# Gated attention and feed-forward kernel: new order of ScalarE's copies, GpSimd's additions and the weight sums

## The edit

In the feed-forward blocks, ScalarE copies p5 to `gate2_sb` first and to `hid_sb[1]` second, and the two first parts of the hidden tiles stand apart. GpSimd adds u2 to `gate2_sb` between the two second parts; each of its two additions waits for the copy that it needs. The scales of the feed-forward are worked out in PSUM by VectorE, ahead of the s4 sums, and applied by ScalarE. Weight sums s3 are cut into pieces of at most 512 columns, and some of GpSimd's weight sums stand between its two operations on a tile of probabilities. The residual of a tile stands behind the scores in every period, and the transfers of the maxima stand in other places of their queue. Places that only declare names or count semaphores are left out.

```diff
@@ -290,6 +290,9 @@
             return (bank(2), down_ps(DUO - 1))[n]
         silu2_ps = bank(7)
+        maxima_ps = psum[:, 2560:2564]
+        bound_ps, scale_ps, inv_ps = (psum[:, 2564 + 4 * i:2567 + 4 * i] for i in range(3))
+        hidden_ps = psum[:, 2576:2577]
         b12_ps = psum[:, 2048 + HALF:2048 + 2 * HALF]
         below_ps = psum[:, 2560:2560 + 2 * HALF]
...
@@ -571,24 +576,23 @@
             load_piece(1, wait=False)
             transpose_rows(2)
             for t in range(NT):
-                if t >= 1:
-                    transpose_probabilities(t - 1)
                 if t == NT - 2:
                     sp.wait_ge(tensor_max, 6)
                     sp.dma_start(gathered[0:1, :].rearrange("a (p k) -> a p k", k=4), tens_max[:, 4:8]) \
                         .then_inc(max_gathered, 16)
+                if t >= 1:
+                    transpose_probabilities(t - 1)
                 if t > NT - TPB:
                     for s in range(2):
                         transpose_duo_rows(t - 1 - (NT - TPB), s)
-                if t == NT - 1:
-                    sp.wait_ge(max_known, 1)
-                    sp.dma_start(all_max[:, 4:8], worst.unsqueeze(1).to_broadcast([1, P, 4])).then_inc(max_spread, 16)
                 for n in PIECES_OF_PERIOD.get(t, ()):
                     if n + 2 < PIECES:
                         load_piece(n + 2)
                 if t + LAG < NT:
                     transpose_rows(t + LAG)
+            sp.wait_ge(max_known, 1)
+            sp.dma_start(all_max[:, 4:8], worst.unsqueeze(1).to_broadcast([1, P, 4])).then_inc(max_spread, 16)
             transpose_probabilities(NT - 1)
             for s in range(2):
                 transpose_duo_rows(TPB - 1, s)
@@ -694,6 +698,7 @@
                 nc.gpsimd.tensor_tensor(by_head(ex[m]), by_head(ex[m]),
                                         row_inv[:, m, :].unsqueeze(2).to_broadcast([P, H, L]), ALU.mult) \
                     .then_inc(probs_ready, 1)
+                weight_sums_while_cast(i)
                 second_part_of_probabilities(i, m)
             def second_part_of_duo_rows(n):
@@ -704,34 +709,39 @@
                         pool.wait_ge(x2_loaded[1], 16 * n)
                     nc.gpsimd.tensor_tensor(lo_rows(a, b), rows, hi_rows(a, b), ALU.subtract).then_inc(x2_lo_ready, 1)
-            weight_sum_steps = [0]
+            s1_parts, s2_parts = segments(s1_of, a21, a22), segments(s2_of, s1_of, a11)
+            s3_parts = segments(a21, a11, a21, 512)
             def sum_of_weights(parts, op):
                 for out, in0, in1 in parts:
                     nc.gpsimd.tensor_tensor(out, in0, in1, op).then_inc(weight_sums, 1)
-                    weight_sum_steps[0] += 1
-
-            def weight_sums_of_period(t):
-
-                s1_parts, s2_parts = segments(s1_of, a21, a22), segments(s2_of, s1_of, a11)
-                s3_parts = segments(a21, a11, a21)
+
+            def weight_sums_while_cast(t):
+
+                if t == 10:
+                    pool.wait_ge(piece_cast, PPW + 5)
+                    sum_of_weights(s1_parts[2:3], ALU.add)
+                elif t == 13:
+                    sum_of_weights(s2_parts[3:4], ALU.subtract)
+                elif t >= 14:
+                    sum_of_weights(s3_parts[t - 14:t - 13], ALU.subtract)
+
+            def weight_sums_after(t):
+
                 if t == 9:
                     pool.wait_ge(piece_cast, PPW + 4)
-                    sum_of_weights(s1_parts[0:3], ALU.add)
+                    sum_of_weights(s1_parts[0:2], ALU.add)
                 elif t == 10:
-                    pool.wait_ge(piece_cast, PPW + 5)
                     sum_of_weights(s1_parts[3:4], ALU.add)
                 elif t == 12:
-                    pool.wait_ge(weight_sums, 4)
+                    pool.wait_ge(weight_sums, S1_POOL)
                     pool.wait_ge(s1_rest, 2)
                     sum_of_weights(s2_parts[2:3], ALU.subtract)
                 elif t == 13:
-                    sum_of_weights(s2_parts[3:], ALU.subtract)
-                elif t == 14:
-                    sum_of_weights(s3_parts[0:1], ALU.subtract)
+                    sum_of_weights(s2_parts[4:], ALU.subtract)
                 elif t == 15:
-                    sum_of_weights(s3_parts[1:], ALU.subtract)
+                    sum_of_weights(s3_parts[2:], ALU.subtract)
             normalisation(X, 0, TPB)
             second_part_of_rows(0, 0)
...
@@ -788,25 +798,28 @@
                     nc.gpsimd.tensor_tensor(w_lo(m, r), w_tmp[:, 0:w], w_hi(m, r), ALU.subtract) \
                         .then_inc(piece_split, 1)
-            def second_parts_of_hidden(n):
-                for d in range(2):
-                    pool.wait_ge(h_hi_ready[d], n + 1)
-                    nc.gpsimd.tensor_tensor(h_part(d, 1, n % JCH), hid_sb[d][n % 2], h_part(d, 0, n % JCH),
-                                            ALU.subtract).then_inc(h_lo_ready[d], 1)
+            def second_part_of_hidden(d, n):
+                pool.wait_ge(h_hi_ready[d], n + 1)
+                nc.gpsimd.tensor_tensor(h_part(d, 1, n % JCH), hid_sb[d][n % 2], h_part(d, 0, n % JCH),
+                                        ALU.subtract).then_inc(h_lo_ready[d], 1)
             def duo(p):
                 for j in range(JCH):
                     n = p * JCH + j
+                    if j:
+                        second_part_of_hidden(0, n - 1)
                     pool.wait_ge(u2_ready, n + 1)
-                    pool.wait_ge(p5_copied_again, n + 1)
+                    pool.wait_ge(p5_copied, n + 1)
                     nc.gpsimd.tensor_tensor(gate2_sb, gate2_sb, u2_sb, ALU.add).then_inc(gate2_begun, 1)
                     if j:
-                        second_parts_of_hidden(n - 1)
+                        second_part_of_hidden(1, n - 1)
                     pool.wait_ge(u3_ready, n + 1)
+                    pool.wait_ge(p5_copied_again, n + 1)
                     nc.gpsimd.tensor_tensor(hid_sb[1][n % 2], hid_sb[1][n % 2], u3_sb, ALU.add).then_inc(up2_ready, 1)
                     if p == 0 and 2 <= j < 4 + NEWTONS:
                         normalisation(X1, DUO, DUO, [j - 2])
-                second_parts_of_hidden(p * JCH + JCH - 1)
+                for d in range(2):
+                    second_part_of_hidden(d, p * JCH + JCH - 1)
             duo(0)
             for i in range(TPB):
@@ -975,11 +988,16 @@
             act.wait_ge(tanh_ready, 2)
             nc.scalar.activation(s1("t_silu"), s1("tanh_f"), ACT.Silu)
-
-            def first_parts_of_hidden(n):
-                for d in range(2):
-                    act.wait_ge(hidden_ready[d], n + 1)
-                    nc.scalar.activation(h_part(d, 0, n % JCH), hid_sb[d][n % 2], ACT.Copy).then_inc(h_hi_ready[d], 1)
+            act.wait_ge(max_spread, 16)
+            act.wait_ge(t_ready, TPB)
+            nc.scalar.activation(maxima_ps, all_max[:, 4:8], ACT.Copy).then_inc(maxima_copied, 1)
+            for k, (factors, name) in enumerate(((sg, "gate_k"), (su, "up_k"), (down_row, "down_k"))):
+                act.wait_ge(factors_ready, k + 1)
+                nc.scalar.activation(factors[:, :], factors[:, :], ACT.Copy, scale=s1(name)).then_inc(ffn_scales_ready, 1)
+
+            def first_part_of_hidden(d, n):
+                act.wait_ge(hidden_ready[d], n + 1)
+                nc.scalar.activation(h_part(d, 0, n % JCH), hid_sb[d][n % 2], ACT.Copy).then_inc(h_hi_ready[d], 1)
             def duo(p):
                 for j in range(JCH):
@@ -989,15 +1007,19 @@
                         act.wait_ge(gate1_ready, n)
                     nc.scalar.activation(p1_sb, p1_ps, ACT.Copy).then_inc(p1_copied, 1)
                     if j:
-                        first_parts_of_hidden(n - 1)
+                        first_part_of_hidden(0, n - 1)
                     act.wait_ge(p5_filled, n + 1)
+                    if n:
+                        act.wait_ge(silu_ready[1], n)
+                    nc.scalar.activation(gate2_sb, p5_ps, ACT.Copy).then_inc(p5_copied, 1)
+                    if j:
+                        first_part_of_hidden(1, n - 1)
+                    act.wait_ge(p2_filled, n + 1)
                     if n >= 2:
                         act.wait_ge(h_lo_ready[1], n - 1)
-                    nc.scalar.activation(hid_sb[1][n % 2], p5_ps, ACT.Copy).then_inc(p5_copied, 1)
-                    act.wait_ge(p2_filled, n + 1)
-                    nc.scalar.activation(gate2_sb, p5_ps, ACT.Copy).then_inc(p5_copied_again, 1)
+                    nc.scalar.activation(hid_sb[1][n % 2], p5_ps, ACT.Copy).then_inc(p5_copied_again, 1)
                     if n == 0:
-                        act.wait_ge(ffn_scales_ready, 1)
+                        act.wait_ge(ffn_scales_ready, 3)
                     act.wait_ge(gate1_ready, n + 1)
                     nc.scalar.activation(gate1_sb, gate1_sb, ACT.Silu, scale=sg[:, j:j + 1]).then_inc(silu_ready[0], 1)
```

(57 more changed lines are left out.)

## What the kernel has to compute

```python
def setup_inputs(...):   # shapes: x (4, 512, 512) f32, ctx (4, 64, 128) f32
    ...
    # wq_gate, wq_up (1408, 512) and wq_down (512, 1408): int32 from 0 to 63
    # s_gate, s_up (1408), s_down (512): f32

def attention(hidden_q, kv_c, Wq, w_kc_q, w_kc_kv, W_qr, W_kr, Wo):   # 16 heads
    q_hk = (hidden_q @ Wq.T).reshape(b, s, H, K)
    q_big = einsum('bshk,hkq->bshq', q_hk, w_kc_q)
    kv_rope = kv_c * cos[None] + rotate_half(kv_c) * sin[None]
    q_r = einsum('bshq,hqr->bhsr', q_big, W_qr)
    k_r = einsum('bld,hdr->bhlr', kv_rope, W_kr)
    attn = softmax(einsum('bhsr,bhlr->bhsl', q_r, k_r), axis=-1)
    ctx_lat = einsum('bhsd,hkd->bshk', einsum('bhsl,bld->bhsd', attn, kv_rope), w_kc_kv)
    return ctx_lat.reshape(b, s, H * K) @ Wo.T

def qlinear(x, wq, scale):
    return einsum('bsd,hd->bsh', x, (wq - 128.0) * scale[:, None])

def ffn(x, ...):
    gate = silu(qlinear(x, wq_gate, s_gate))
    up = qlinear(x, wq_up, s_up)
    return qlinear(gate * up, wq_down, s_down)

x = x + tanh(g_xattn[0]) * attention(layernorm(x), ctx, ...)
x = x + tanh(g_ffn[0]) * ffn(layernorm(x), ...)
```

## Where the time went without the edit

| | |
|---|---|
| time, median of 3 | 506.51 us (505.26 to 508.33) |
| the profiled execution's own time | 507.3 us |
| its span | 505.5 us |
| TensorE busy | 470.8 us (93%), 2202 matmuls |
| VectorE busy | 332.5 us (66%) |
| ScalarE busy | 258.0 us (51%) |
| GpSimd busy | 253.0 us (50%) |
| granted TensorE clock, mean | 0.983 |

### One profiled run, no edit

The page is one execution under the profiler, slowest core; times in us unless marked ns, Lnnn a source line. Parts: engine busy times, 40 slices in busy tenths (PEclk is TensorE's granted clock), DMA queues, the critical chain, the costliest instruction groups (busy, mean ns, idle before and its releaser), DMA issues.

```text
span 505.5 us, 6384 instructions
## 1 busy us (share of the span) xinstructions
PE 470.8 (93%) x2202; PEld 221.8 (44%) x2202; DVE 332.5 (66%) x507; ACT 258.0 (51%) x347; POOL 253.0 (50%) x273
## 2 busy tenths in 40 slices
PE   8979999899999999999969999896999998986997
PEld 5624488344444444444324433332444443332444
DVE  1766898746898777788898666664545656565223
ACT  3677968325574465576605555566443655554000
POOL 0000004368775568878854687657352656757000
PEclk9999999999999999999989999997999999998899
DMA  8993033935677965787660000000883000000111
GB/s 281 422 381 128 12 95 101 292 64 99 130 167 160 228 134 114 179 167 142 116 117 3 0 1 1 0 2 27 185 148 99 1 0 0 2 1 1 41 62 64
DMA packets 89903, 52.65 MB, mean 104 GB/s; under 512 B 81552, under 2 KB 82064, under 8 KB 88464
## 3 DMA queue, kind: packets, MB, share of 16 engines
q1 hardware_dynamic: 89584, 52.10, 39.9%
q10 hardware_dynamic: 288, 0.16, 0.2%
HBM read 28.13 MB, written 4.19 MB: 64 GB/s over the span
## 4 chain that ended last, share of the span: by engine, by line
PE 48%; POOL 24%; ACT 11%; DMA 5%; issue 4%; DVE 4%; SPq 2%; POOLq 0%; ACTq 0%; DVEq 0%
PE psum L1619 14%; PE psum L1570 13%; PE psum L1555 11%; POOL v_region L794 7%; POOL work L802 5%; POOL work L806 5%; PE psum L1517 4%; PE psum L1590 4%; DMA v_region<-in_wo 3%; DVE work L1360 3%; ACT g_region L829 2%; POOL g_region L794 2%; ACT work L996 2%; ACT work L998 2%; PE psum L1467 1%
## 5 line engine op out<-in xcount | busy, mean ns | idle before, releaser
L1590 PE MATMUL psum<-v_region,g_region 128*128 128x512 f16 x544 | 126.3, 380 | 7.8 <-DVE work L1368 6.0
L1570 PE MATMUL psum<-v_region,work 128*128 (+1 forms) x384 | 86.6, 383 | 4.5 <-DMA work<-spare 3.3
L1590 PEld LDWEIGHTS psum<-v_region,g_region 128*128 128x128 f16 x544 | 50.3, 98 | 80.8 <-DVE work L1368 10.8
L1555 PE MATMUL psum<-g_region,work 128*128 (+1 forms) x360 | 80.2, 379 | 2.7 <-DVE row_inv L1222 1.5
L802 POOL TENSOR_TENSOR work<-work 128x512 f32<-128x512 f32 x22 | 27.9, 1269 | 66.5 <-ACT work L998 57.3
L1570 PEld LDWEIGHTS psum<-v_region,work 128*128 128x128 f16 x384 | 37.8, 99 | 51.2 <-DMA work<-spare 3.7
L1619 PE MATMUL psum<-g_region,v_region 128*128 128x512 f16 (+1 forms) x246 | 56.9, 363 | 0.0
L1555 PEld LDWEIGHTS psum<-g_region,work 128*128 128x128 f16 x360 | 35.0, 98 | 45.8 <-issue 2.4
L1619 PE MATMUL psum<-g_region 128*128 128x512 f16 x128 | 40.2, 423 | 8.3 <-POOL v_region L794 8.3
L688 POOL TENSOR_TENSOR spare<-work,spare 128x1024 f16<-128x1024 f32 x16 | 34.1, 2131 | 19.9 <-ACT spare L903 19.9
L1386 DVE TENSOR_TENSOR psum<-psum,down_row 128x512 f32<-128x512 f32 x15 | 10.5, 700 | 43.4 <-PE psum L1619 43.4
(11 more groups left out here) (149 smaller groups left out, 806.3 us busy)
## 6 DMA issues: line engine op xcount, KB each, us to landing
work<-in_wffn SPq DMA_DIRECT2D x15, 512.0 KB, 4.7
x_res<-in_wq SPq DMA_DIRECT2D x4, 1024.0 KB, 16.0
out<-spare SPq DMA_DIRECT2D x15, 256.0 KB, 2.0
g_region<-in_wkcq SPq DMA_DIRECT2D x4, 768.0 KB, 15.6
v_region<-in_wo SPq DMA_DIRECT2D x3, 1024.0 KB, 14.2
x_res<-in_x SPq DMA_DIRECT2D x3, 1024.0 KB, 5.2
g_region<-in_wqr SPq DMA_DIRECT2D x4, 384.0 KB, 14.3
g_region<-in_wkckv SPq DMA_DIRECT2D x1, 1024.0 KB, 6.5
```

The lines of the kernel that those rows point to most:

```text
L1555: last = nc.tensor.matmul(scores_ps(k)[:, n * 512:(n + 1) * 512], xt[:, m, sx, c, :], g_at(sy, c, b, n), start=c == 0 and sx + sy == 0, st ...
L1570: last = nc.tensor.matmul(out_ps(k), pt[:, m, sx, q, :], v_at(q, sy, b), start=q == 0 and sx + sy == 0, stop=q == PAIRS - 1 and sx == 1)
L1590: last = nc.tensor.matmul(ps, blocks(w, c), operand(o, sx, c), start=begin and c == 0 and (sx, w) == terms[0], stop=end and c == 1 and (sx ...
```

## Timing with the edit

The edit saved 5.6% of the run time.

| | before | after |
|---|---|---|
| time, median | 507.06 us | 478.49 us (477.13 to 479.62) |
| after / before | | 0.9438, 95% interval 0.9396 to 0.948 |
| span of the profiled execution | 505.5 us | 477.8 us |
| first feed-forward matmul | 264.76 us | 264.35 us |
| first duo, blocks and down products | 118.58 us | 105.27 us |

The account below looks back on a forecast made before the run. It took TensorE, at 6.15 us per feed-forward period, to set the pace once GpSimd's 7.31 us ring was cut: 506.5 - 20 (two duos) - 2 (end of attention) = 484.5 us, between 478 and 492 us.

Parts of the forecast that it names:

- The ring: Feed-forward blocks: the round of waits from one L1360 to the next falls from 7.31 us to about 5.2 us.
- TensorE's block: Feed-forward blocks: 28 matmuls need 6.15 us and set the period, saving 1.15 us in nine periods, 10.4 us per duo.
- The end of a duo: Last second part and down products: no further gain there, so about 10 us per whole duo, 20 us for two.
- The rival: Feed-forward periods: denser TensorE gets clock 0.75, period 8.2 us, kernel about 525 us; slower by over 0.5%: chance 0.04.
- the 7 of the clock strip: Profile page's slice marked 7, cited as an example of a denser TensorE being granted less clock.
- The end of attention: Ahead of the duos: moving GpSimd's 2.12 us weight sum shortens TensorE's 3.25 us transpose wait, about 2 us gained.
- VectorE's last sums of weight blocks (s4): Sums moved behind the scales, where GpSimd should be idle; counted as nothing.

## Looking back

### Why the prediction was right in the main, and short at the end of a duo

**The main cause.** The forecast was 484.5 us, between 478 and 492 us; the measured 478.49 us lies inside that by only 0.5 us. Before, each feed-forward block took 7.31 us because of a ring: GpSimd's first addition, both low parts of the hidden tiles (2.2 us), its second addition, VectorE's product, ScalarE's cast and two copies, and again the first addition. TensorE needs 6.04 us for a block's 28 matmuls. The change takes one low part and part of ScalarE's work off the ring. With the new order alone in the old kernel, the time fell from 507.79 to 481.91 us (ratio 0.9469); with everything but the new order it was 506.34 us (0.9956), so the order gave 26 to 27 of the 28.6 us.

**The ring, forecast as falling from 7.31 us to 5.2 us, below TensorE: right in that it fell below.** The 308 matmuls of each duo's blocks ran in 66.48 and 66.64 us without a gap. The 5.2 us themselves cannot be read, as TensorE now sets the pace. The two halves of the order, put alone into the old kernel, gave periods of 6.25 and 6.19 us, beside 6.3 and 6.2 us by the durations round the ring; these kernels took 483.55 and 483.4 us, so either half gives nearly the whole gain.

**TensorE's block, forecast at 6.15 us: a little long.** It took 6.04 us. Blocks and stalls together gave 21.5 us in the two duos where I had 20: the blocks' matmuls went from 73.2 and 73.1 us to 66.5 and 66.6 us (13.2 us), and the stalls behind them, twice 4.13 us, went away (8.3 us).

**The end of a duo, forecast as giving nothing more ("about 10 us, not more"): this term was mis-sized.** I took TensorE's restart after the last stall, at 346.76 us, as a point behind which nothing changes. But the rows behind it were slow. TensorE had stalled for 1.29 and 2.84 us, and then ran from 346.76 to 352.00 us at a granted clock of 0.54, and in the second duo from 465.20 to 470.50 us at 0.50. In all, its down products took 40.8 and 41.4 us with the stalls taken off (337.98 to 382.94 us and 456.45 to 501.98 us, less 4.13 us each), against 37.99 and 38.06 us in the changed kernel. That is 6.2 us in two duos which no term of the sum held. About 5.2 of them are the clock: the 156 and 178 matmuls behind the stalls took 36.18 and 36.74 us, and 33.84 and 33.91 us where ScalarE's copies alone had the new order and the clock stayed at 1.00. The remaining 1 us lies at the edges of the stalls and was not taken apart. With the 6.2 us, and 0.4 us less for a longer gap between the duos, the two duos gave 27.3 us in the traces and not 20. The numbers were in front of me: 156 matmuls in 36.18 us are 0.232 us each, against 0.220 in the blocks. With TensorE made to pause 4.69 us ahead of the down products, the changed kernel took 492.96 us; the span grew by 12.7 us for 9.4 us of pauses. The Trainium skill, "TensorE: Matmul & The Clock Gate", section "HAM oscillation — how this bites in real kernels", says that idle gaps bring the clock down to half and that the penalty is the throttled time multiplied by one half. The trace agrees: 5.24 us at 0.54 are 2.4 us, an estimate by that rule, and 2.3 us were lost behind the stalls of the first duo.

**The rival, that a denser TensorE is granted less clock: wrong, and the wrong way round.** I took the 7 of the clock strip for a sign of load. It lies over 341 to 354 us, that is over the stalls at the end of the first duo and the slow stretch behind them. The changed kernel has denser matmuls and a mean clock of 0.992 in place of 0.983. In the blocks it is 1.00. The 525 us that I gave for this rival do not follow from its terms either: 506.5 us, plus twenty periods of 0.9 us, less 2 us, are 522.5 us.

**The end of attention, forecast at 2 us: near in size, but not shown to come from there.** The parts of the change outside the blocks gave 2.2 us alone (0.4%, interval 0.2 to 0.7%). The step was that GpSimd's weight sum no longer delays the last tile, so that TensorE's wait of 3.25 us for its transpose goes. The transpose did start 1.1 us earlier, although that execution began its attention loop 1.7 us later, and that wait went. But a new wait of 3.57 us appeared ahead of the 15th tile's products, for a flag that VectorE now wrote at 251.2 us and not at 238.0 us. From the start of the 13th tile's products to the first block the kernel before took 28.4 us and three kernels with the same attention 27.3 to 27.6 us. With the changed attention the changed kernel took 26.2 us, the one with the pauses 27.3 us and the one with the old order of the blocks 27.6 us. So the traces do not say where the 2.2 us arise. The three of the changed attention differ mostly by the clock behind the new wait: its 48 matmuls took 12.14, 13.23 and 13.46 us. With the flag alone put back the kernel took 478.78 us, the same time: the last tile's transpose and an unnamed wait before the first block took over, and a clock of 0.66 behind them. So the flag's place is not worth correcting by itself.

**VectorE's last sums of weight blocks (s4), to run beside an idle GpSimd and counted at nothing: the premise was wrong.** GpSimd was not idle there; its own weight sums ran from 255.97 to 260.38 us, in pieces of 512 columns, beside s4 from 256.51 to 261.40 us.

### What to carry to other kernels

When several engines hand tiles round a ring, sum the durations from one instruction to its next occurrence and compare that with the busiest engine's time for the same block; take work off the ring only until it is under that engine. When a change removes stalls of TensorE, count also the slow matmuls behind them: compare the time per matmul there with that of an unbroken stretch. Where a wait's named releaser had long been done, look for a flag or a register read in the code ahead of the instruction.

### What the runs showed of the hardware that I had not expected

A stall of 1.3 us left TensorE's clock at 1.00; stalls of 1.29 and 2.84 us in a row, or one of 4.69 us, brought it down for some of the next 5 us. How long varied: behind the stalls of 1.29 and 2.84 us the mean over that stretch was 0.54 and 0.50 in the two duos before, and 0.75 and 0.54 in the changed kernel with the old order of the blocks; behind the two pauses of 4.69 us it was 0.71 and 0.67.

VectorE's additions of two fp16 tiles in SBUF (s4, 2816 columns) took 10.1 us before, and 4.9 us in their new place. Before, timeline, VectorE:

```profile
250.71 3.30 DVE L1316 TENSOR_TENSOR v_region<-g_region 128x256 f16<-128x256 f16 x2
...
260.55 0.28 DVE L1316 TENSOR_TENSOR sums_rest<-g_region,v_region 128x256 f16<-128x256 f16 x1
```

After:

```profile
256.51 1.92 DVE L1356 TENSOR_TENSOR v_region<-g_region 128x256 f16<-128x256 f16 x2
...
261.12 0.28 DVE L1356 TENSOR_TENSOR sums_rest<-g_region,v_region 128x256 f16<-128x256 f16 x1
```

The last, a 256-column piece that ran beside an idle GpSimd, took 0.28 us in both, where the first two took about 1.65 us each before and 0.96 after, with GpSimd's instructions of 1.7 to 2.1 us beside them before and of 1.1 us after. The Trainium skill, "SBUF — State Buffer", section "Who interferes with whom", says that a VectorE instruction with two SBUF inputs contends with a GpSimd instruction that reads SBUF, and that the ports which they share are an exclusive lock. These rows fit that; no run took GpSimd's work away to test it. The s4 sums were off the chain that ended last in both kernels. With GpSimd's additions alone in the new order, that chain ran through them for 10.1 us from 252.43 us on.
